# One program instead of four before the first edge pass of a graph network

## The edit

`setup`, `edge_keys`, `group_starts` and `project` become one program, `prepare`, in which each wait has its own semaphore. The loads are issued in another order, and the node features on ScalarE's queue. For the keys, the edge lists are read as they lie in memory, 1,616 consecutive edges to a partition; a second copy of the destinations comes in the layout of columns (`dst_cols`), and the first destination of each block as a short list (`dst_first`). The projection takes tiles of 128 rows (the last has 106), only ScalarE copies its results out of PSUM, and x transposed lies in `c.sums`, which is zeroed behind the projection. `place_rows` and the `place_windows` ahead of the attention become `place`; the row table gets 208 rows in place of 202, so that it is moved as 104 partitions in place of 101. The layouts of the inputs are made on the host, ahead of the launch.

```diff
-HALF_NB = NB // 2
+ROWS = 16 * -(-NB // 16)
+ROWS_P = ROWS // 2
...
+
...
+        width = NB * COLS
+        xt = c.sums[0:D + 1, 0:N]
+        rows = sb("kvq_rows", [P, 2, PSTEPS * PT, 3 * D])
...
+        dst_i = c.rel[:, 0:width].bitcast(I32)
+        flat_i = sb("flat_i", [P, 2, width], I32)
+        dst_k, src_k = flat_i[:, 0, :], flat_i[:, 1, :]
...
+        halves = [tile[:, 0:per // 2 * EPB].rearrange("p (j e) -> p j e", e=EPB) for tile in (c.local_t, c.y_t)]
+        ps_r = ctx.enter_context(psum(nc, "ps_r", [P, 3, PT, 512], F32))
...
+        whole, last = N // P, N % P
+        steps_p = -(-whole // PT) + 1
+        groups = steps_p // PSTEPS
+        assert whole % PT == 0 and steps_p % PSTEPS == 0 and last
...
+        def stores(sp, table, of, n, sem):
+            first = n * PSTEPS * PT
+            k = full(n)
+            sp.dma_start(table[first * P:(first + k) * P, :].rearrange("(k p) f -> p k f", p=P), of[:, 0:k, :]).then_inc(sem, 16)
+            if n == groups - 1:
+                sp.dma_start(table[whole * P:N, :], of[0:last, k, :]).then_inc(sem, 16)
+
+        def landed(n):
+            return 16 * ((n + 1) // 2 + (n == groups))
...
+                def load(to, of, sem):
+                    sp.dma_start(to, of).then_inc(s[sem], 16)
+
+                def store_kv(n):
+                    sp.wait_ge(s["copied"], (n + 1) * PSTEPS)
+                    stores(sp, c.kv_table, rows[:, n % 2, :, 0:2 * D], n, stored[n % 2])
+
+                def store_q(n):
+                    sp.wait_ge(s["parts_made"], n + 1)
+                    stores(sp, c.q_table, parts[:, n % 2, :, :, :].rearrange("p k a f -> p k (a f)"), n, q_stored[n % 2])
+
+                load(first_i[:, :], A["dst_first"].to_broadcast([P, NB]), "first_loaded")
+                load(xt[0:D, :], A["x_T"], "x_loaded")
+                load(src_k, A["src"].rearrange("b p g -> (b p g)").rearrange("(q n) -> q n", q=P), "flat_loaded")
+                load(dst_k, A["dst"].rearrange("b p g -> (b p g)").rearrange("(q n) -> q n", q=P), "flat_loaded")
+                for i, k in enumerate(("k", "v", "q")):
+                    load(c.w_kvq[0:D, i, :], A[f"L0_gnn_W{k}"], "kvq_loaded")
+                    load(c.w_kvq[D:D + 1, i, :], A[f"L0_gnn_b{k}"], "kvq_loaded")
+                load(dst_i, A["dst_cols"], "dst_loaded")
...
+                for to, of in rest:
+                    load(to, of, "rest_loaded")
                 sp.wait_ge(s["padded"], 1)
-                sp.dma_start(c.q_table[N:N + WIN, :], zero[:, :]).then_inc(s["loaded"], 16)
-                sp.wait_ge(s["loaded"], 16 * len(loads) + 16)
+                sp.dma_start(c.q_table[N:N + WIN, :], zero[:, :]).then_inc(s["pad_stored"], 16)
+                sp.wait_ge(s["keys_made"], 1)
+                sp.dma_start(c.edge_keys.rearrange("(q n) a -> q (n a)", q=P), keys[:, :, :].rearrange("p n a -> p (n a)"))\
+                    .then_inc(s["keys_stored"], 16)
+                store_kv(0)
+                for n in range(1, groups):
+                    store_kv(n)
+                    store_q(n - 1)
+                sp.wait_ge(s["counted"], 1)
+                sp.dma_start(c.starts_d.rearrange("o (p j) -> (o p) j", j=per), start_i[0:TN, :]).then_inc(s["starts_stored"], 16)
+                store_q(groups - 1)
+                sp.wait_ge(s["starts_stored"], 16)
+                sp.dma_start(c.starts[:, :], c.starts_d).then_inc(s["starts_loaded"], 16)
+                sp.wait_ge(s["starts_loaded"], 16)
+                sp.wait_ge(s["rest_loaded"], 16 * len(rest))
+                sp.wait_ge(s["pad_stored"], 16)
+                sp.wait_ge(s["keys_stored"], 16)
+                sp.wait_ge(s["x_nodes_loaded"], 16)
+                for half in range(2):
+                    sp.wait_ge(stored[half], landed(groups - half))
+                    sp.wait_ge(q_stored[half], landed(groups - half))
 
             @block.gpsimd
...
+                pool.wait_ge(s["iota_made"], 3)
+                pool.memset(xt[D:D + 1, :], 1.0).then_inc(s["ones_made"], 1)
+                pool.wait_ge(s["ones_made"], 1)
...
+                pool.wait_ge(s["block_found"], 1)
+                for j in range(per):
+                    to = halves[j // (per // 2)][:, j % (per // 2), :].bitcast(I32)
+                    pool.indirect_dma_start(to, None, A["dst_rows"], bass.IndirectOffsetOnAxis(ap=block_i[:, j:j + 1], axis=0))\
+                        .then_inc(s[f"rows_loaded{j // (per // 2)}"], 16)
+
+                pool.wait_ge(s["multiplied"], steps_p)
+                pool.memset(c.sums[:, :], 0.0).then_inc(s["set_up"], 1)
 
             @block.tensor
...
+                pe.sem_inc(s["set_up"], 1)
+                pe.wait_ge(s["kvq_loaded"], 16 * 6)
+                for i in range(steps_p):
+                    if i >= 3:
+                        pe.wait_ge(s["copied"], i - 2)
+                    for k in range(PT if i < steps_p - 1 else 1):
+                        first = (i * PT + k) * P
+                        size = min(P, N - first)
+                        ins = pe.matmul(ps_r[0:size, i % 3, k, 0:3 * D], xt[:, first:first + size], w, start=True, stop=True)
                     ins.then_inc(s["multiplied"], 1)
+                pe.wait_ge(s["inside_counted"], 1)
+                pe.matmul(ps[:, 0:1], ones[:, :], count[:, 0:1], start=True, stop=True).then_inc(s["summed"], 1)
             @block.scalar
...
+                act.dma_start(c.x_nodes[:, :, :], A["x"].rearrange("(t p) f -> p t f", p=TN)).then_inc(s["x_nodes_loaded"], 16)
+                for n in range(groups):
+                    if n >= 2:
+                        act.wait_ge(stored[n % 2], 16 * (n // 2))
+                        act.wait_ge(s["left_made"], n - 1)
+                    for i in range(n * PSTEPS, (n + 1) * PSTEPS):
...
                         act.wait_ge(s["multiplied"], i + 1)
+                        act.activation(rows[0:size, half, k:k + count_k, :], ps_r[0:size, i % 3, 0:count_k, 0:3 * D], ACT.Copy)\
+                            .then_inc(s["copied"], 1)
                     if n:
                         split(n - 1)
             @block.vector
...
+                def search(h):
+                    of = slice(h * (per // 2), (h + 1) * (per // 2))
+                    tile = halves[h]
+                    dve.wait_ge(s[f"rows_loaded{h}"], 16 * (per // 2))
+                    then(dve.tensor_tensor(tile, tile.bitcast(I32), bound[:, of].unsqueeze(2)
+                                           .to_broadcast([P, per // 2, EPB]), ALU.is_lt))
+                    return ch.inc(dve.tensor_reduce(edges_f[:, of], tile, AX_X, ALU.add))
...
+                dve.wait_ge(s["first_loaded"], 16)
+                then(dve.tensor_copy(c.first_dst[:, :], first_i[:, :]))
+                then(dve.tensor_tensor(below[:, :, :], c.first_dst[:, :].unsqueeze(1).to_broadcast([P, per, NB]),
+                                       bound[:, :].unsqueeze(2).to_broadcast([P, per, NB]), ALU.is_lt))
+                then(dve.tensor_reduce(block_f[:, :], below[:, :, :], AX_X, ALU.add))
+                then(dve.tensor_scalar(block_f[:, :], block_f[:, :], -1.0, 0.0, ALU.add, ALU.max))
+                dve.tensor_copy(block_i[:, :], block_f[:, :]).then_inc(s["block_found"], 1)
+
+                dve.wait_ge(s["flat_loaded"], 32)
+                made = ch.inc(dve.tensor_scalar(tile_i, src_k, -(TN - 1) / 2, 1.0 / TN, ALU.add, ALU.mult))
+                group_i = inside.bitcast(I32)
+                made_group = ch.inc(dve.tensor_scalar(group_i, dst_k, -(GROUP - 1) / 2, 1.0 / GROUP, ALU.add, ALU.mult))
+                ch.wait(made)
+                made = ch.inc(dve.scalar_tensor_tensor(out=local_f, in0=tile_i, scalar=float(-TN), in1=src_k,
+                                                       op0=ALU.mult, op1=ALU.add))
+                dve.scalar_tensor_tensor(out=keys[:, :, 0], in0=dst_k, scalar=float(TILES), in1=tile_i,
+                                         op0=ALU.mult, op1=ALU.add)
+                ch.wait(made_group)
+                ch.wait(made)
+                dve.scalar_tensor_tensor(out=keys[:, :, 1], in0=group_i, scalar=float(WIDE), in1=local_f,
+                                         op0=ALU.mult, op1=ALU.add).then_inc(s["keys_made"], 1)
+                search(0)
+                search(1)
+                split(0)
+                dve.wait_ge(s["dst_loaded"], 16)
+                dve.wait_ge(s["keys_made"], 1)
+                then(dve.tensor_copy(c.dst_f[:, :], dst_i))
+                split(1)
+                rel = c.rel[:, 0:width]
+                then(dve.tensor_tensor(rel.rearrange("p (b g) -> p b g", g=COLS),
+                                       c.dst_f[:, :].rearrange("p (b g) -> p b g", g=COLS),
+                                       c.first_dst[:, :].unsqueeze(2).to_broadcast([P, NB, COLS]), ALU.subtract))
+                then(dve.tensor_scalar(inside, rel, 0.0, None, ALU.is_ge))
```

(132 more changed lines are left out.)

209 lines of the change are left out of this document (51 added, 158 removed).

## The program it belongs to

```python
x = _layernorm(x + attention(x, edge_index, edge_attr_96, ...))   # K, Q, V of nodes; score per edge; segment sums
x = _layernorm(x + mean_of_neighbours(x, edge_index, ...))
x = _layernorm(x + convolutions(x, edge_index, ...))
x = _layernorm(x + sum_of_relu(x[src] + edge_attr_96, ...))

def attention(x, edge_index, edge_attr, Wq, bq, Wk, bk, We, be, Wv, bv):
    Q_h = (x @ Wq + bq).reshape(N, H, D)
    K_h = (x @ Wk + bk).reshape(N, H, D)
    V_h = (x @ Wv + bv).reshape(N, H, D)
    E = (edge_attr @ We + be).reshape(-1, H, D)
    score = K_h[src_idx] * Q_h[dst_idx] / sqrt(D) * E
    score = exp(clip(score.sum(-1, keepdims=True), -5.0, 5.0))
    wV = segment_sum(V_h[src_idx] * score, dst_idx)
    Z = segment_sum(score, dst_idx)
    return (wV / (Z + 1e-06)).reshape(N, H * D)
```

## Baseline

| what | value |
|---|---|
| median of 3 runs | 5845.55 us (5843.9 to 5848.97) |
| the profiled execution | 5837.06 us, span 5835.3 us |
| TensorE busy, share of the span | 3271.9 us, 56% |
| VectorE busy | 2293.0 us, 39% |
| ScalarE busy | 968.2 us, 17% |
| GpSimd busy | 3210.1 us, 55% |
| granted TensorE clock, mean over the span | 0.677 of full speed |

### Profiler output for the unedited kernel

How to read it: one execution, slowest core, us unless ns; L and a number is a source line. 1 busy time by engine, 2 the same in 40 slices (tenths; PEclk the granted TensorE clock), 3 DMA queues, 4 the chain that set the end, 5 groups by cost and what they waited for, 6 DMA issues and landing times. The chain is left out here.

```text
span 5835.3 us, 79505 instructions
## 1 busy us (share of the span) xinstructions
PE 3271.9 (56%) x22508; PEld 3092.7 (53%) x22508; DVE 2293.0 (39%) x3944; ACT 968.2 (17%) x2461; POOL 3210.1 (55%) x3299
## 2 busy tenths in 40 slices
PE   0257777777777777599699995222222222222224
PEld 0157766677767767499699995222222222222222
DVE  3267777787778777600311111111111111111113
ACT  0112222222222222311422121000000000000001
POOL 1067777777777777400100002777777777777770
PEclk9666777666677767599799997555555555555555
DMA  6256666666666666322122332333333333333320
GB/s 79 79 124 163 165 169 160 162 166 170 161 162 166 168 169 161 98 110 117 62 115 110 118 119 74 78 78 76 76 77 76 79 77 76 77 77 77 79 68 17
DMA packets 593573, 646.59 MB, mean 111 GB/s; under 512 B 405750, under 2 KB 444149, under 8 KB 593171
## 3 DMA queue, kind: packets, MB, share of 16 engines
q1 hardware_dynamic: 462547, 399.34, 24.4%
q0 software_dynamic: 130720, 243.74, 17.7%
HBM read 588.36 MB, written 54.36 MB: 110 GB/s over the span
## 5 line engine op out<-in xcount | busy, mean ns | idle before, releaser
L987 POOL DMA_INDIRECT got<-node_table,idx x1616 | 1560.7, 966 | 1228.5 <-DMA idx<-src_in 712.0
L693 POOL DMA_INDIRECT spare<-kv_table,idx x1616 | 1582.3, 979 | 493.3 <-issue 489.4
L1004 PE MATMUL ps_seg<-onehot,msg 128*96 128x42 f32 x3232 | 557.3, 365 | 1550.5 <-ACT msg L1015 1550.5
L1004 PEld LDWEIGHTS ps_seg<-onehot,msg 128*96 128x96 f32 x3232 | 532.4, 277 | 1575.4 <-issue 1575.4
L731 PE MATMUL ps_e<-w_e,local_t 97*128 97x96 f32 x3232 | 614.7, 369 | 489.1 <-DVE key_edge L848 364.8
L1042 DVE TENSOR_TENSOR total<-got,attr 128x768 f32<-128x768 f32 x202 | 195.8, 969 | 1751.1 <-DMA got<-node_table,idx 1751.1
L731 PEld LDWEIGHTS ps_e<-w_e,local_t 97*128 97x128 f32 x3232 | 577.0, 276 | 504.0 <-issue 429.0
L1834 PE MATMUL node_ps<-spare,half_strips 125*125 125x288 bf16 x5000 | 636.1, 287 | 10.2 <-POOL spare L1788 10.2
L1834 PEld LDWEIGHTS node_ps<-spare,half_strips 125*125 125x125 fp8e4 x5000 | 617.3, 137 | 13.8 <-issue 10.4
L720 PE MATMUL ps_pair<-spare,local_t 128*125 128x250 bf16 x2500 | 519.4, 364 | 34.8 <-ACT strips L763 29.3
L763 ACT ACTIVATE strips<-ps_pair 125x500 fp8e4<-125x500 f32 x625 | 387.6, 624 | 627.3 <-PE ps_pair L720 603.1
(11 more groups left out here) (218 smaller groups left out, 2858.4 us busy)
## 6 DMA issues: line engine op xcount, KB each, us to landing
half_strips<-adjacency SPq DMA_DIRECT2D x150, 762.9 KB
local_t<-edge_attr_T_in SPq DMA_DIRECT2D x202, 384.0 KB, 7.1
attr<-edge_attr_in SPq DMA_DIRECT2D x201, 384.0 KB, 3.1
rel_row<-rel_rows SPq DMA_DIRECT2D x202, 252.0 KB
adjacency<-strips SPq DMA_DIRECT2D x25, 1525.9 KB
spare<-kv_table,idx POOLq DMA_INDIRECT x1616
got<-node_table,idx POOLq DMA_INDIRECT x1616
keys<-edge_keys SPq DMA_DIRECT2D x1250, 2.0 KB
```

The lines of the kernel that those rows point to most:

```text
L693: pool.indirect_dma_start(got[:, slot, g, :], None, c.kv_table[:, :], bass.IndirectOffsetOnAxis(ap=idx[:, h, at:at + 1], axis=0))\
L987: pool.indirect_dma_start(got[:, slot, g, :], None, table[:, :], bass.IndirectOffsetOnAxis(ap=idx[:, slot, g:g + 1], axis=0))\
L1004: ins = pe.matmul(ps_seg[0:D, slot, 0:WIN], of[:, slot, g, :], onehot[:, slot, g, :], start=(g == 0), stop=(g == COLS - 1))
```

## A guess before measuring

The prediction took standalone transfers, no engine, to bound the kernel ahead of the attention pass. About 105 us of preparation and 20 of row stage start that pass at 125 us, not 322, 197 us less: 5,648 us, range 5,618 to 5,684.

## Timing with the edit

Run time went down by 3.6%.

The changed kernel takes 5631.59 us (median of 4 runs, 5625.51 to 5634.78) against 5844.73 us (4 runs); the ratio is 0.9635, with a 95% interval of 0.9618 to 0.9651. The profiled execution took 5625.51 us, with a span of 5623.8 us against 5835.3.

A forecast was written before the change was run, and what follows sets the result against it.

The forecast's parts named there:

- The mechanism: Ahead of the attention pass: overlapping transfers that stood alone starts that pass at about 125 us in place of 322.
- the pass itself and all behind it would stay as they were: From the attention pass on: the 5,500 us run the same instructions on the same data.
- The spread over DMA engines: Row table and projection stores: 104 partitions and 128-row tiles spread wider; the old row load ran as if on one of 16.
- The row stage: Row table's load, VectorE work, store and clearing: about 20 us, with about 5 us for each transfer.
- The preparation: New stage ahead of the row stage, added up by bytes: about 105 us with clearing.
- 39 us for the loads: Preparation: some 7.3 MB of loads at the x load's rate, about 185 GB/s, take about 39 us.
- 20 us for the row gathers and the store of the keys: Preparation: these 6.9 MB fall partly between loads and stores and add 20 us.
- The term for the stores: Stores of K, V and Q in the preparation: 8.4 MB at twice the old 106 GB/s, 40 us.
- The second path, through VectorE: Preparation: keys, about 22 us of searching, then the first split, which holds back ScalarE's copies; almost as long as the bytes.
- The prediction's strongest way to the other side: Spread no better, ScalarE's queue stalling the copies, and clock lost in the edge pass together would give 5,870 us.

## Afterwards

### Why the prediction was right, and which of its terms were off

The forecast was 5,648 us (5,618 to 5,684); measured were 5631.59 us. The mechanism was right, and the gain was larger than forecast: 213.1 us by the medians, in place of 197. By the traces it is 209.9 us ahead of the attention pass; of the 12.9 us beyond the forecast, 6.2 lie in the preparation and 6.7 in the row stage. That the pass itself and all behind it would stay as they were held to 1.6 us.

**The main cause.** Before the attention pass the kernel waited for transfers that stood alone and were badly spread. The change lets that pass start at 112.12 us in place of 322.05 in the traces, 209.9 of the 211.5 us by which the span shrank. With four parts of it taken back together (the order, the length of the runs in the edge lists and keys, 128 rows per projection tile, and 104 partitions for the row table) the pass started at 297.89 us again, and the kernel took 0.9963 of the time of before. So those four parts make 185.8 us of the 209.9.

**No part dominates.** Each was taken back alone, and the traces read. In the serial order of before, with the same instructions and transfers, the attention pass starts 59.9 us later; with the edge lists loaded and the keys stored in runs of 32 and 64 bytes 54.1 us later; with projection tiles of 125 rows 51.0 us; with a row table that is moved as 101 partitions 42.4 us. The medians of the timed runs, with the changed kernel put at 0.9635 of the time of before on that chip, give 61, 49, 55 and 43 us, an estimate that agrees to within about 5 us. The sum by the traces, 207.4 us, is more than the 185.8 that the parts cost together: in a kernel that is serial anyway, short runs cost 39.8 us in place of 54.1 and tiles of 125 rows 43.1 in place of 51.0. That fits slow transfers that, in the overlapped kernel, hold up others beside and behind them.

**The spread over DMA engines, forecast as a mechanism, is shown.** The prediction read from the rate of the load of the row table, 24 GB/s, that it runs on one DMA engine of 16, and expected 104 partitions and tiles of 128 rows to spread wider. With 101 partitions the DMA share is 0.06 and the load takes 34.0 us (98.76 to 132.79); with 104 it is 0.59, and the load takes 6.9 us, waits at both ends included. With 125 rows the stores of the projection run at a share of 0.35 and 107 GB/s; with 128 rows, between 60 and 90 us, at 0.74 to 0.82 and 228 to 256 GB/s. The Trainium skill, DMA: Bandwidth & Descriptors, "Why a DMA increments its semaphore by 16 and not by 1", says that a transfer uses the largest number of engines up to 16 that divides the outermost sizes of both sides. By that rule 101 gives 1, 125 gives 5 and 128 gives 16, and the traces agree for the first two (0.06 is 1/16; 0.35 is a little over 5/16). For 104 it gives 13; the measured mean share of 0.59 over the load holds its start and end too, so it neither confirms nor denies the 13.

**The row stage was mis-sized.** The prediction gave it 20 us, with 5 us for each transfer. It took 13.3 us: the load is complete 6.9 us after its issue, VectorE needs 1.9 us, and 4.4 us behind the issue of the store the next pass begins, with the store's landing and the clearing in them. What the prediction had left for VectorE and the clearing, about 10 us beside the two transfers, was too much.

**The preparation came out close, partly by luck.** The prediction gave it 105 us; it took 98.8, as two errors partly cancel. It had 39 us for the loads, at the 185 GB/s of a single one, and 20 us for the row gathers and the store of the keys, 59 us in all beside the stores; but the first store of the projection was issued at 40.24 us. With many loads and the row gathers in flight the engines moved 348 GB/s between 20 and 40 us, and 354 with the first stores between 40 and 50; and of the 2.4 MB of node features only 0.35 MB moved in the first 39 us. The term for the stores was 40 us at twice the old rate, 212 GB/s. They went on until about 92 us, 52 us, with a pause in them; between 60 and 90 us SyncE's queue moved 6.04 MB, 201 GB/s, and the rest of the 228 to 256 GB/s was the node features.

**The second path, through VectorE, was named but not sized.** The prediction said that the first split of Q waits behind 22 us of searching and holds ScalarE back. It does: the split runs at 55.63 us, and between 50 and 60 us the DMA share falls to 0.40. But with that split moved in front of the second search, to 46.58 us, the attention pass started at 112.04 in place of 112.12 us. That wait alone doesn't set the end: the lead shrinks to 2.45 us at the next split, which waits for the second search. What sets the last 40 us of the preparation was not found; it is neither that wait alone, nor full DMA engines (0.67 to 0.80 busy between 60 and 90 us in that run). Not tried was the load of the node features, which still lies on 125 partitions and moves beside the stores until about 82 us.

**Short runs cost more than their transfer time.** The run with the edge lists and the keys by columns was expected to lose 25 to 35 us and lost 54.1. SyncE stood 61.37 us in the issue of the second list, and the weights behind it in the queue came so late that the projection began at 81.15 in place of 31.57 us. From 62 to 80 us that list moved alone, at 53 GB/s. Ahead of it, between 45 and 62 us, 1.24 of the 1.37 MB that moved were node features, on 125 partitions and on the other queue, and the first list came on by 0.13 MB. So the loss is the lists' own transfer time and a wait beside a badly spread transfer. The kernel before shows the node features' part by itself: the issue of the first weights took 23.29 us, and while it stood the node features moved alone, at 96 GB/s with a share of 0.36, much as the stores of 125 rows did (106 GB/s, 0.35). No run loads the node features on more engines, so how the loss divides is not shown. Bytes saved have no part in the gain: the changed kernel even loads one list more.

**What didn't happen.** The prediction's strongest way to the other side had 104 partitions and 128 rows spread no better, ScalarE's queue stalled by the node features, and a lower clock behind the denser start. The spread is answered above. The issue of the node features took 0.57 us on ScalarE's sequencer. The mean granted clock is 0.668 of full speed in place of 0.677, yet from the start of the attention pass to the end the kernel takes 5511.7 us in place of 5513.3, so the lower mean cost nothing that can be seen.

**The rest.** Some 24.2 us of the gain remain when all four parts are taken back. By the traces, and not by a run of its own, 14.4 us of them lie ahead of the keys, whose first operation is at 65.30 us in that run and at 79.67 us before, where VectorE waited 18.24 us for a source list that was loaded alone; and 3.7 us lie in the row stage (56.1 us in place of 59.8), which took two programs. Of the other 6.1 us, 5.6 lie in the computation of the keys: from its first operation to the issue of their store 7.2 us pass in that run, and 12.8 before.

### What to carry to other kernels

Read the DMA share in a window in which a transfer runs alone. Here 0.06 and 0.35 came from outermost dimensions of 101 and 125; padding to 104 was worth 42 us and re-tiling to 128 51 us, with no byte saved. Look for the same in what the change leaves: the node features of this kernel still go in tiles of 125. A one-time stage of 5% of the span can be worth merging into one program when its trace shows waits, one after the other, with nothing beside them; size its loads by the rate of many transfers in flight, here 348 to 354 GB/s against 185 for one. Before moving work to close one visible wait, follow what waits next: here 9 us won at one split were 0.1 us at the end.

### What was not expected of the hardware

Many transfers in flight moved 348 to 354 GB/s (share 0.97 to 1.00), where a load of 2.3 MB alone, on 96 partitions, had gone at about 185 GB/s with a share of 0.81, its start and end included. And an issue stood for 61.37 us in the sequencer, with all that was behind it, until the list ahead of it had nearly landed (63.66 against 64.5 us); in the last 17 us of this that list came on by only 0.13 MB, while a transfer on 125 partitions moved 1.24 MB on another queue.
